# Issuing an attention unit's value matmuls as two pairs instead of four single groups

**Profiler page.** The page is one execution under the profiler, slowest core; times in us unless marked ns, Lnnn a source line. Parts: engine busy times, 40 slices in busy tenths (PEclk is TensorE's granted clock), DMA queues, the critical chain, the costliest instruction groups (busy, mean ns, idle before and its releaser), DMA issues. The chain is left out here.

```text
span 1095.0 us, 14088 instructions
## 1 busy us (share of the span) xinstructions
PE 816.0 (75%) x4728; PEld 390.9 (36%) x4728; DVE 839.0 (77%) x1260; ACT 661.9 (60%) x1144; POOL 328.2 (30%) x515
## 2 busy tenths in 40 slices
PE   0136300656899999999874899999999999998444
PEld 0134100442566666666651233332233223322112
DVE  5764688776899999999821888889988888894364
ACT  2676570022477878787762277777677677766355
POOL 1603205002014343434333233333333333333013
PEclk9977755787999999999886599999999999999868
DMA  9900100000001011101391011322234222000066
GB/s 326 354 1 1 58 0 0 1 1 1 1 1 31 1 30 30 30 1 30 64 139 29 2 37 38 39 38 37 38 51 52 41 41 40 2 2 2 18 181 109
DMA packets 49529, 51.92 MB, mean 47 GB/s; under 512 B 7600, under 2 KB 38320, under 8 KB 48944
## 3 DMA queue, kind: packets, MB, share of 16 engines
q1 hardware_dynamic: 44080, 46.42, 18.6%
q0 software_dynamic: 5376, 4.59, 2.8%
HBM read 34.34 MB, written 16.25 MB: 46 GB/s over the span
## 5 line engine op out<-in xcount | busy, mean ns | idle before, releaser
L1212 ACT ACTIVATE mem<-ps 128x512 f32<-128x512 f32 x512 | 280.9, 612 | 130.2 <-PE ps L1148 126.8
L1233 DVE TENSOR_REDUCE mem<-ps 128x2 f32<-128x1024 f32 x256 | 305.5, 1222 | 65.8 <-PE ps L1163 60.4
L1148 PE MATMUL ps<-mem 99*128 99x512 bf16 x512 | 181.2, 387 | 4.9 <-ACT mem L1212 2.2
L1163 PE MATMUL ps<-mem 96*128 96x512 bf16 x512 | 161.4, 399 | 24.4 <-DVE mem L1233 14.4
L1177 PE MATMUL ps<-mem 128*32 128x512 f32 x1024 | 136.8, 609 | 0.0
L1148 PEld LDWEIGHTS ps<-mem 99*128 99x128 bf16 x512 | 49.0, 97 | 167.8 <-ACT mem L1212 105.6
L956 DVE TENSOR_TENSOR mem<-mem 128x1024 f32<-128x1024 f32 x64 | 83.0, 1297 | 0.0
L423 PE MATMUL ps<-mem 128*128 128x512 f32 x32 | 20.2, 718 | 82.3 <-DVE mem L645 79.1
L955 DVE TENSOR_TENSOR mem<-mem 128x1024 f32<-128x1024 f32 x64 | 77.9, 1217 | 0.2
L889 PE MATMUL ps<-mem 128*128 128x128 f32 x512 | 73.9, 289 | 4.8 <-ACT mem L789 4.8
L1163 PEld LDWEIGHTS ps<-mem 96*128 96x128 bf16 x512 | 46.2, 99 | 78.8 <-DVE mem L1233 34.7
(11 more groups left out here) (216 smaller groups left out, 1403.8 us busy)
## 6 DMA issues: line engine op xcount, KB each, us to landing
mem<-q_parts SPq DMA_DIRECT2D x96, 128.0 KB, 4.1
q_parts<-mem SPq DMA_DIRECT2D x24, 256.0 KB, 3.0
mem<-in_x SPq DMA_DIRECT2D x4, 1024.0 KB, 9.4
mem<-in_L_ffn_w_gate SPq DMA_DIRECT2D x4, 1024.0 KB, 13.8
mem<-in_L_ffn_w_up SPq DMA_DIRECT2D x4, 1024.0 KB, 14.4
mem<-in_L_ffn_w_down SPq DMA_DIRECT2D x4, 1024.0 KB, 16.2
out<-mem SPq DMA_DIRECT2D x16, 256.0 KB, 3.0
out<-mem POOLq DMA_DIRECT2D x16, 256.0 KB, 3.8
```

The costliest lines, as they stand in the source:

```text
L1148: pe.matmul(ST[:, BANKS[n], :], KS[0:ROWS, d, k, t * P:(t + 1) * P], QS[0:ROWS, d, G * k + j, :], start=True, stop=True).then_inc(st_ps, 1)
L1163: ins = pe.matmul(SM[use(g, c)][:, h, :], QS[0:KROWS, d, G * k + 2 * (c % 2) + h, t * P:(t + 1) * P], KS[0:KROWS, d, k, :], start=True, st ...
L1212: act.activation(PT[:, g % 2 * TB + n // G, n % G, :], ST[:, BANKS[n], :], ACT.Exp, scale=HD ** -0.5).then_inc(e_ok, 1)
L1233: v.tensor_reduce(MX[:, g % 2, 2 * (c % 2):2 * (c % 2) + 2, c // 2:c // 2 + 1], SM[use(g, c)], AX.X, ALU.max, negate=True).then_inc(mx_ok, 1)
```

**Old kernel.**

| | before |
|---|---|
| median of 3 runs | 1095.21 us (1093.36 to 1095.32) |
| the profiled execution: time / span | 1096.83 us / 1095.0 us |
| busy, share of the span: PE, DVE, ACT, POOL | 75%, 77%, 60%, 30% |
| 680 to 720 us (attention), busy of 40.00 us: PE, DVE, ACT | 39.59, 33.29, 29.23 us |
| granted TensorE clock, 640 to 1000 us | 1.00 of full speed |

**Reference program.**

```python
x = x + L0_xattn(ctx_512, layernorm(x), Wq, Wk, gamma)
x = x + L0_ffn(layernorm(x), w_gate, w_up, w_down)
x = x + L1_xattn(layernorm(x), ctx_512, ctx_512)   # the change is here
x = x + L1_ffn(layernorm(x), weight)
...
def L1_xattn(q, k, v):                    # B, S, E = 4, 512, 512
    qh = q.reshape(b, s, 8, 4, 16).transpose(0, 2, 3, 1, 4)
    kh = k.reshape(b, s, 8, 16).transpose(0, 2, 1, 3)
    vh = v.reshape(b, s, 8, 16).transpose(0, 2, 1, 3)
    scores = einsum('bkgsd,bktd->bkgst', qh, kh) / sqrt(16)
    attn = softmax(scores, axis=-1)
    out = einsum('bkgst,bktd->bkgsd', attn, vh)
    return out.transpose(0, 3, 1, 2, 4).reshape(b, s, 512)
```

**Patch.** All four groups of unit u - 3 are now issued in step u: the groups 0 and 1 together behind the fourth score (by then two complete rows of the step have been issued), and the groups 2 and 3 together behind the eighth score (four complete rows). Before, group 0 stood at the end of step u - 1, group 1 behind the second score, group 2 behind the fourth and group 3 behind the eighth. `late(t)` calls `values` for group t. Nothing else is changed.

```diff
-                        if quot and (t, j) in ((0, 1), (0, 3), (1, 3)):
-                            late({(0, 1): 1, (0, 3): 2, (1, 3): 3}[t, j])
+                        if quot and (t, j) in ((0, 3), (1, 3)):
+                            late(2 * t)
+                            late(2 * t + 1)
                     if quot and t == 2:
                         pe.wait_ge(o_ok, u - 2)
...
-                if main:
-                    values(u - 2, (g - 2) % KV, b if g >= 2 else b - 1, 0)
             steps(pe, step)
```

**Forecast.** VectorE and TensorE bound a unit by turns; two value groups moved to where TensorE leads add 1.7 us a unit, 49 us over 29 steps, less 2 us, so 47 us more: 1142 us, range 1126 to 1154 (8 in 10).

**Effect.** New time over old: 1.0455, so slower.

| | before | after |
|---|---|---|
| median | 1094.85 us (4 runs) | 1144.60 us (4 runs, 1143.95 to 1146.16) |
| ratio, 95% interval | | 1.0455 (1.044 to 1.0469) |
| busy, share of the span: PE, DVE, ACT | 75%, 77%, 60% | 72%, 73%, 58% |
| a plain unit of attention | 12.22 us | 13.64 us |
| a unit that also normalises (4 of 8 in three batches) | mostly 13.21, mean 13.28 us | 14.40 us |

The change costs 49.75 us. A unit's length is read as the distance between two like instructions on VectorE, one unit apart.

What follows compares the result with a forecast made beforehand.

Steps and rivals of the forecast that it cites:

- The direction: Whole kernel: the change makes it slower, chance 0.92; faster 0.05, within 0.2% 0.03.
- its sum, 47 us: Whole kernel: 29 steps with complete rows and values add 49 us, less 2 us in normalising steps, leaving 47 us.
- The second group of a pair: Value matmuls on TensorE: second group of a pair estimated at 0.85 us, under the 1.00 us of a lone one.
- The VectorE stretch ... gets no shorter: VectorE's gapless stretch, fifth row maximum through next unit's first: moving two value groups out from under it shortens it by nothing.
- the 1.7 us a unit of the sum: Each unit: two groups moved to where TensorE leads add 2 x 0.85 = 1.7 us.
- the prediction took off 2 us: Steps that also normalise on VectorE: they use some of the new idle time, an estimated 2 us in all.
- The way to the other side: Row maxima have slack to bridge a pair; only saved filling and gaps count, about 0.4 us a unit, 1084 us; faster 0.05.

**Why the prediction was right, and where its sum was not.**

**Main cause.** Two of a unit's four value groups ran under a stretch in which VectorE is busy without a gap and TensorE has to wait for it anyway. The change moved them into the part of the unit in which the other engines wait for TensorE. A plain unit went from 12.22 to 13.64 us: VectorE idled 0.86 us longer before the third row maximum (1.60 for 0.74) and 0.85 us longer before the fifth (1.33 for 0.48), and 0.31 us came back elsewhere. With only one of the two groups moved out, the kernel took 1114.03 us against 1095.38; with a pair formed from the two groups that already stood where TensorE leads, 1094.22 us. So it is the place of the groups and not their pairing, though no run moved a group out without pairing it. A further 10.15 us of the 49.75 came from TensorE's clock.

**The direction and the total.** The prediction was 1142 us, in a range of 1126 to 1154; 1144.60 us was measured. That its sum, 47 us, came so close to the 49.75 us that were lost is luck: a term that was too large and one that was missing offset each other. The direction was not luck: with the clock kept up the kernel took 1134.45 us, still in the range.

**The second group of a pair, estimated at 0.85 us of TensorE's time: right.** A pair held TensorE for 1.86 us, a lone group for 1.00 us, so the second cost 0.86 us. Whether the saving is in the filling of the array or in a gap, as the prediction supposed, no run shows.

**"The VectorE stretch ... gets no shorter": wrong, by 0.31 us a unit.** The prediction took the stretch in which VectorE is busy as full, so that taking TensorE's work out of it could give nothing back. From the fifth maximum to the next unit's second one it went from 7.42 to 7.11 us. Part of that, 0.15 us, is the idle time before the second maximum (0.52 for 0.67 us): the second row now starts 0.05 us after the first maximum ends (704.54, after 701.01 + 3.48), where it had to queue behind a value group and a score. Another 0.14 us is the run of three maxima at the unit's seam (3.48 for 3.62 us). So the 1.7 us a unit of the sum measured 1.42. In the units that also normalise the difference was 14.40 - 13.28 = 1.12 us on average, so over 12 of them 3.6 us were hidden, where the prediction took off 2 us. Over 17 plain units and these 12 that makes 17 x 1.42 + 12 x 1.12 = 37.6 us, for 47; the changed kernel with TensorE's idle time filled by matmuls that nobody needs, which kept the clock up, lay 39.07 us over the kernel before.

**The clock: missing from the sum, 10.15 us.** The prediction priced every group at the full clock of 2.4 GHz that TensorE had held all through the stage. By taking the groups out of TensorE's waits the change left TensorE idle there (waits of 0.46, 0.30 and 0.64 us in one unit), and in seven units the clock was granted at its lower level, 1.2 GHz, for some microseconds after them; one pair took 2.88 us instead of 1.92. These seven units were together 13.6 us longer than their like. Filling those waits with four matmuls a unit that nobody needs kept the clock at 1.00 from 640 to 1000 us and took the kernel from 1144.60 to 1134.45 us. The Trainium skill, in "TensorE: Matmul & The Clock Gate", section "A second HAM failure mode: psum-queue depth-cycling", tells of a kernel whose short waits between groups of matmuls were frequent enough to make the clock go to and fro between its two levels; this trace agrees, with stretches at 0.50 and at 1.00 a few microseconds apart.

**The way to the other side** (the maxima bridge a pair and only the saving of pairing counts, 0.4 us a unit, 1084 us) did not come about: VectorE had nothing in hand and starved for 1.33 and 1.60 us behind the pairs. By the prediction's own 1.00 and 0.85 us the saving would have been 0.30 us a unit.

**What to carry to other kernels.**

Where two engines lead by turns within a unit, ask of each piece of work under which engine's stretch it lies. Work under the other engine's unbroken stretch can be nearly free where it is, and moving it out can cost most of its length, however well it is packed in its new place: here two groups that took 0.86 us each behind another cost 1.42 us a unit, as 0.31 us came back. Count also what an engine does with the time that is set free: a TensorE that waits more often may be granted less clock, and then even the work that was not moved gets longer.

**What was not expected of the hardware.**

TensorE's granted clock fell to 0.50 in a stage in which no wait of TensorE between 645 and 1045 us was over 0.85 us, and adding matmuls to that kernel made it faster by 10.15 us. The kernel before, too, had single waits of TensorE of 0.85 us, and no such fall between 640 and 1000 us; with only one group moved out there was none either, though TensorE waited 0.78 us in a plain unit. In the changed kernel a unit whose clock held has the same three waits of TensorE ahead of its second row (0.45, 0.30 and 0.64 us) as one whose clock fell (0.46, 0.30 and 0.64 us). Which series of waits brings the clock down, and why it was seven units and not all, stays open.
